# Filling, splitting and transposing in another order and on other engines at the start of an adaLN transformer block

### What is the reference?

```python
mod = (silu(c) @ wmod).reshape(4, 6, 1, -1)          # c: 4 x 256, wmod: 256 x 1536
sa, ca, ga, sb, cb, gb = (mod[:, i] for i in range(6))
h = layernorm(x) * (1 + ca) + sa                     # x: 4 x 256 x 256, fp32
q, k, v = h @ Wq + bq, h @ Wk + bk, h @ Wv + bv      # 256 x 256 each
a = softmax(q k^T / 16) per head (16 heads of 16)
x = x + guard(ga) * ((a @ v) @ Wo + bo)
h = layernorm(x) * (1 + cb) + sb
gates = softmax(top_k(h @ gate_kernel, 2))
x = x + guard(gb) * sum_e gates_e * ((silu(h @ w0_e) * (h @ w1_e)) @ wo_e)
```

### What does the change do?

- On GpSimd, the fill of `va` comes ahead of the first `rstd`, and the two fills of `ks` are gone from there. ScalarE makes them, by copying a broadcast one: the first ahead of the weights, the second after the modulation of sequence 0.
- The split of Wq, Wk, Wv, one instruction for all three on either engine, becomes one for each matrix, each with its own semaphore wait; VectorE's three are spread between its other steps.
- VectorE splits `hT` by halves (k = 0, 1), each after its own wait.
- TensorE makes the product for the modulation ahead of the transposes of sequence 0, and transposes the identity 24 times at the start and 12 times before the first projection; nobody reads those results.

```diff
--- before.py
+++ after.py
@@ -208,11 +208,12 @@
         x_in = [sem(f"x_in{b}") for b in range(B)]
         c_in = sem("c_in")
         wmod_in = [sem(f"wmod_in{i}") for i in range(2)]
-        wraw_in = [sem(f"wraw_in{i}") for i in range(2)]
+        wraw_in = [sem(f"wraw_in{i}") for i in range(4)]
         whi_ok = sem("whi_ok")
         small_in = sem("small_in")
         ident_ok = sem("ident_ok")
-        zero_ok = sem("zero_ok")
+        one_ok = sem("one_ok")
+        ks_ones_ok = sem("ks_ones_ok")
         ones_ok = sem("ones_ok")
         dve_chain = sem("dve_chain")
         pool_chain = sem("pool_chain")
@@ -326,7 +327,7 @@
                 else:
                     engine.wait_ge(k_out[p], unloaded(b))
                     if b < 2:
-                        engine.wait_ge(ones_ok, 2 + p)
+                        engine.wait_ge(ks_ones_ok, 1 + p)
                 for hp in range(2):
                     r = HR * hp + DH * row
                     src = scratch[b, kind].rearrange("(g h d) t -> h d g t", g=NG, h=2)[hp]
@@ -345,7 +346,7 @@
                              x[b].rearrange("(t p) d -> p t d", p=P)).then_inc(x_in[b], 16)
 
             def load_w(i, w):
-                sp.dma_start(w_raw[:, i], rows(w)).then_inc(wraw_in[i // 3], 16)
+                sp.dma_start(w_raw[:, i], rows(w)).then_inc(wraw_in[i], 16)
 
 
             sp.dma_start(cT_sb[:], rows(cT)).then_inc(c_in, 16)
@@ -408,7 +409,7 @@
             for i, (r, c) in ((GA, (32, 0)), (SBI, (32, D)), (CB1, (64, 0)), (GB, (64, D))):
                 sp.dma_start(mod_d[i], mrow[r:r + B, c:c + D]).then_inc(mod_out, 16)
             sp.wait_ge(mod_out, 64)
-            sp.wait_ge(wsplit_ok, 2)
+            sp.wait_ge(wsplit_ok, 4)
             for i in range(4):
                 sp.dma_start(gates[:, i], mod_d[i].partition_broadcast(P)).then_inc(gates_in, 16)
             for b in range(B):
@@ -489,6 +490,7 @@
                 ins.then_inc(pool_chain, 1)
                 pool.wait_ge(pool_chain, chain[0])
 
+            nc.gpsimd.memset(ones8[:], 1.0).then_inc(one_ok, 1)
             link(nc.gpsimd.memset(ident[:], 0.0))
             nc.gpsimd.affine_select(out=ident[:], in_=ident[:], compare_op=ALU.not_equal, fill=1.0, base=0,
                                     pattern=[[-1, P]], channel_multiplier=1).then_inc(ident_ok, 1)
@@ -502,11 +504,9 @@
                 stack_part(pool, third_in, b, ((qs, 1, 2), (ks, 2, 2)))
 
             link(nc.gpsimd.memset(mhalf[:], -0.5))
+            nc.gpsimd.memset(va[:], 1.0).then_inc(ones_ok, 1)
             rsqrt(0, 0)
-            nc.gpsimd.memset(va[:], 1.0).then_inc(ones_ok, 1)
             rsqrt(0, 1)
-            for p in range(2):
-                nc.gpsimd.memset(ks[:, p].bitcast(F32), 1.0).then_inc(ones_ok, 1)
 
 
             for t, pattern, base, mult in ((iota8[:], [[1, NE]], 0, 0), (region[:], [[B * L, NE]], 0, 0),
@@ -516,7 +516,6 @@
             nc.gpsimd.affine_select(out=upper[:], in_=upper[:], compare_op=ALU.is_gt, fill=0.0, base=0,
                                     pattern=[[1, P]], channel_multiplier=-1)
             nc.gpsimd.memset(info[:], 0)
-            nc.gpsimd.memset(ones8[:], 1.0)
             nc.gpsimd.memset(ones_bf[:], 1.0).then_inc(const_ok, 1)
             link(nc.gpsimd.memset(pad_info[:], 0))
             nc.gpsimd.iota(pad_info[:, :, TOK], [[0, NB]], base=B * L, channel_multiplier=1).then_inc(pad_ok, 1)
@@ -618,6 +617,11 @@
             act.wait_ge(c_in, 16)
             nc.scalar.activation(sc[:], cT_sb[:], ACT.Silu).then_inc(silu_ok, 1)
 
+            def fill_ks(i):
+
+                nc.scalar.activation(ks[:, i].rearrange("p g t -> p (g t)"), ones8[:, 0:1].broadcast_to([P, NG * L]),
+                                     ACT.Copy).then_inc(ks_ones_ok, 1)
+
             def modulate(b):
 
                 act.wait_ge(hT_ps, b + 1)
@@ -680,17 +684,23 @@
                 act.wait_ge(dlt_ok, b + 1)
                 nc.scalar.activation(edlt[:], dlt[:], ACT.Exp).then_inc(edlt_ok, 1)
 
-            act.wait_ge(wraw_in[0], 48)
-            nc.scalar.activation(whi[:, 0:3], w_raw[:, 0:3], ACT.Copy).then_inc(whi_ok, 1)
+            def split_weights(i):
+                act.wait_ge(wraw_in[i], 16)
+                nc.scalar.activation(whi[:, i], w_raw[:, i], ACT.Copy).then_inc(whi_ok, 1)
+
+            act.wait_ge(one_ok, 1)
+            fill_ks(0)
+            for i in range(3):
+                split_weights(i)
             modulate(0)
+            fill_ks(1)
             keep_qk(0)
             modulate(1)
             act.wait_ge(mod_ps, 2)
             for n in (1, 2):
                 nc.scalar.activation(mrow[32 * n:32 * n + B, :], ps_s[0][32 * n:32 * n + B].rearrange("p a b -> p (a b)"),
                                      ACT.Copy).then_inc(mrow23_ok, 1)
-            act.wait_ge(wraw_in[1], 16)
-            nc.scalar.activation(whi[:, 3], w_raw[:, 3], ACT.Copy).then_inc(whi_ok, 1)
+            split_weights(3)
             keep_qk(1)
             modulate(2)
             keep_qk(2)
@@ -820,11 +830,13 @@
                 last.then_inc(h1n_ok, 1)
 
             def split_h(b):
-                dve.wait_ge(hT_ok, KC * (b + 1))
                 if b:
                     dve.wait_ge(v_ps, b)
-                link(nc.vector.tensor_copy(hhi[:], hT[:]))
-                nc.vector.tensor_tensor(hlo[:], hT[:], hhi[:].bitcast(F32), ALU.subtract).then_inc(h_ok, 1)
+                for k in range(KC):
+                    dve.wait_ge(hT_ok, KC * b + k + 1)
+                    link(nc.vector.tensor_copy(hhi[:, k], hT[:, k]))
+                    last = nc.vector.tensor_tensor(hlo[:, k], hT[:, k], hhi[:, k].bitcast(F32), ALU.subtract)
+                last.then_inc(h_ok, 1)
 
             def keep_lo(b, i):
 
@@ -996,30 +1008,31 @@
                 nc.vector.tensor_copy(tblock_i[:, j], rows[0:1, 0:j.stop - j.start])
                 nc.vector.tensor_copy(texp_i[:, j], rows[0:1, P:P + j.stop - j.start]).then_inc(plan_ok, 1)
 
-            def split_weights(i, s):
+            def split_weights(i):
 
                 dve.wait_ge(whi_ok, i + 1)
-                nc.vector.tensor_tensor(wlo[:, s], w_raw[:, s], whi[:, s].bitcast(F32),
-                                        ALU.subtract).then_inc(wsplit_ok, 1)
+                nc.vector.tensor_tensor(wlo[:, i], w_raw[:, i], whi[:, i].bitcast(F32), ALU.subtract).then_inc(wsplit_ok, 1)
 
             dve.wait_ge(x_in[0], 16)
             variance(0, 0)
             normalise(0)
-            split_weights(0, slice(0, 3))
-
+
+            split_weights(0)
             dve.wait_ge(mod_ps, 1)
             nc.vector.tensor_copy(mrow[0:B, :], ps_s[0][0:B].rearrange("p a b -> p (a b)")).then_inc(mrow_ok, 1)
+            split_weights(1)
             dve.wait_ge(modT_ps, 1)
             nc.vector.tensor_copy(modT[:, 0:2, :], ps_s[1][:, 0, 0:2 * B].rearrange("p (j b) -> p j b", j=2))
             nc.vector.tensor_scalar(modT[:, 2:4, :], ps_s[1][:, 0, 2 * B:4 * B].rearrange("p (j b) -> p j b", j=2),
                                     1.0, None, ALU.add).then_inc(modT_ok, 1)
+            split_weights(2)
             split_h(0)
             dve.wait_ge(x_in[1], 16)
             variance(0, 1)
             normalise(1)
             keep_qkv(0)
             split_h(1)
-            split_weights(1, slice(3, 4))
+            split_weights(3)
             dve.wait_ge(x_in[2], 16)
             variance(0, 2)
             dve.wait_ge(x_in[3], 16)
@@ -1195,7 +1208,7 @@
             def project_part(b, n):
 
                 if n == 0:
-                    pe.wait_ge(wsplit_ok, 1)
+                    pe.wait_ge(wsplit_ok, 3)
                     pe.wait_ge(h_ok, b + 1)
                     if b >= 3:
                         pe.wait_ge(exp_ok, NG * (b - 2))
@@ -1293,7 +1306,7 @@
             def project_o(b):
                 pe.wait_ge(olo_ok, b + 1)
                 take_w()
-                pe.wait_ge(wsplit_ok, 2)
+                pe.wait_ge(wsplit_ok, 4)
                 for qt in range(QT):
                     for k in range(KC):
                         c = slice(P * qt, P * qt + P)
@@ -1349,8 +1362,13 @@
                 last.then_inc(rank_ps, 1)
                 w_reader[0] = (pos_ok, b + 1)
 
+            def keep_warm(n):
+
+                for _ in range(n):
+                    nc.tensor.transpose(ps_t[1][:, 1, 0:P], ident[:], ident[:])
+
             pe.wait_ge(ident_ok, 1)
-            h_columns(0)
+            keep_warm(24)
 
             def modulation(thirds):
 
@@ -1364,10 +1382,12 @@
             pe.wait_ge(silu_ok, 1)
             pe.wait_ge(wmod_in[0], 16)
             modulation((0,))
+            h_columns(0)
             pe.wait_ge(mrow_ok, 1)
             for j in range(4):
                 last = nc.tensor.transpose(ps_s[1][:, 0, B * j:B * j + B], mrow[0:B, P * j:P * j + P], ident[0:B, 0:B])
             last.then_inc(modT_ps, 1)
+            keep_warm(12)
             project(0)
             h_columns(1)
```

### What did one profiled run look like?

One profiled execution on the slowest core, in us unless ns is written; L12 is line 12 of the kernel. 1 busy time (PEld: TensorE's weight loads), 2 busy tenths in 40 slices (PEclk: granted clock), 3 DMA queues, 4 the chain that ended last, 5 costly groups with the idle time before them and its releaser, 6 DMA issues.

```text
span 353.3 us, 5183 instructions
## 1 busy us (share of the span) xinstructions
PE 254.7 (72%) x1492; PEld 191.9 (54%) x1493; DVE 218.6 (62%) x461; ACT 136.0 (38%) x206; POOL 126.1 (36%) x126
## 2 busy tenths in 40 slices
PE   0596386787696439798744588799999999999300
PEld 0185274456564226455423466688888888888200
DVE  4487458763558425853576479778777777874132
ACT  2224112353054205243604275555755665662100
POOL 4073200008301330104131423665665565574311
PEclk9969657596668655855975598999999999999955
DMA  7619995599920990007060540324323423432262
GB/s 225 222 58 188 212 120 139 185 322 275 329 76 30 133 254 36 2 32 242 30 231 11 163 164 3 44 49 62 49 42 60 60 36 56 60 43 36 29 181 71
DMA packets 38548, 40.27 MB, mean 114 GB/s; under 512 B 10768, under 2 KB 31904, under 8 KB 38528
## 3 DMA queue, kind: packets, MB, share of 16 engines
q1 hardware_dynamic: 32512, 30.81, 32.2%
q0 software_dynamic: 6016, 9.21, 15.6%
HBM read 29.08 MB, written 10.80 MB: 113 GB/s over the span
## 4 chain that ended last, share of the span: by engine, by line
DMA 42%; PE 23%; DVE 15%; issue 9%; SPq 4%; POOL 2%; ACT 2%; POOLq 0%; DVEq 0%; ACTq 0%
DMA mixture_sums<-ys,ets 27%; DMA ks<-qk_scratch 8%; PE ps_s L1233 4%; PE ps_pv L1271 4%; DVE mx L859 3%; PE ps_t L1183 3%; PE ps_t L1258 3%; SPq L333 3%; DMA xg<-h_rows,etg 2%; DVE h1n L818 2%; PE ps_w L1183 2%; PE ps_w L1280 1%; DMA acc<-mixture_sums 1%; DMA routed<-info,slot 1%; DVE stats L807 1%
## 5 line engine op out<-in xcount | busy, mean ns | idle before, releaser
L583 POOL DMA_INDIRECT mixture_sums<-ys,ets x23 | 47.1, 2048 | 41.8 <-DMA mixture_sums<-ys,ets 41.5
L1105 DVE TENSOR_TENSOR elo<-w,ehi 128x1024 fp32r<-128x1024 f32 x46 | 55.8, 1220 | 8.0 <-ACT ehi L735 6.9
L859 DVE TENSOR_REDUCE mx<-ps_s 128x2 f32<-128x512 f32 x64 | 41.1, 685 | 27.3 <-PE ps_s L1233 27.2
L655 ACT ACTIVATE probs<-ps_t 128x1024 f32<-128x1024 f32 x32 | 31.9, 1026 | 45.6 <-PE ps_t L1258 45.5
L735 ACT ACTIVATE ehi<-w 128x1024 fp32r x46 | 46.0, 1055 | 0.8 <-issue 0.8
L1233 PE MATMUL ps_s<-ks,qs 48*128 48x256 f32 x128 | 26.5, 404 | 26.6 <-DMA ks<-qk_scratch 16.3
L1463 PE MATMUL ps_s<-wex,iT 128*128 x184 | 43.7, 380 | 0.9 <-DVE iT L1090 0.9
L1183 PE MATMUL ps_t<-ehi,xhi 128*128 128x512 f32 x92 | 39.2, 426 | 0.2 <-DVE xlo L1095 0.2
L1183 PE MATMUL ps_t<-ehi,xlo 128*128 128x512 f32 x92 | 37.2, 404 | 0.0
L1183 PE MATMUL ps_t<-elo,xhi 128*128 128x512 f32 x92 | 37.0, 402 | 0.0
L1233 PEld LDWEIGHTS ps_s<-ks,qs 48*128 48x128 f32 x128 | 18.9, 267 | 32.7 <-DVE mx L859 12.3
(11 more groups left out here) (173 smaller groups left out, 439.2 us busy)
## 6 DMA issues: line engine op xcount, KB each, us to landing
w<-L_ffn_w_kernel SPq DMA_DIRECT2D x16, 512.0 KB, 7.8
qk_scratch<-qk SPq DMA_DIRECT2D x16, 256.0 KB, 4.1
wex<-L_ffn_wo_kernel SPq DMA_DIRECT2D x8, 512.0 KB, 5.7
qs<-qk_scratch SPq DMA_DIRECT2D x16, 128.0 KB, 6.7
ks<-qk_scratch SPq DMA_DIRECT2D x16, 128.0 KB, 9.3
gates<-mod_scratch SPq DMA_DIRECT2D x4, 512.0 KB, 5.8
wmod_sb<-L_wmod SPq DMA_DIRECT2D x3, 512.0 KB, 5.8
mixture_sums<-h2T SPq DMA_DIRECT2D x1, 1152.0 KB, 5.0
```

Source lines behind the costliest of these rows:

```text
L583: nc.gpsimd.indirect_dma_start(out=acc_d, out_offset=bass.IndirectOffsetOnAxis(ap=ets[par][:, TOK:TOK + 1], axis=0), in_=ys[par][:], in_of ...
L655: nc.scalar.activation(probs[:, g % 4], ps_t[g % 2][:], ACT.Exp, scale=1.0 / DH).then_inc(exp_ok, 1)
L859: nc.vector.reduce_max(mx[:, b % 2, qt, NG * hp + 2 * gg:NG * hp + 2 * gg + 2], ps_s[hp][:], AX.X).then_inc(mx_ok, 1)
L1105: nc.vector.tensor_tensor(elo[par][:, k, :], w01[:, bass.ds(e, 1), k, :].rearrange("p e f -> p (e f)"), ehi[par][:, k, :].bitcast(F32), AL ...
```

### How fast was the old version?

| | before |
|---|---|
| median of 3 runs | 354.93 us (351.76 to 355.87) |
| the profiled execution: its time, its span | 355.01 us, 353.3 us |
| busy: PE, DVE, ACT, POOL | 72%, 62%, 38%, 36% of the span |
| mean granted clock of TensorE | 0.805 of full speed |
| chain that ended last, by engine | DMA 42%, PE 23%, DVE 15%, issue 9%, POOL 2% |
| its largest links | `mixture_sums` 27%, `ks<-qk_scratch` 8%, `ps_s` 4% |

### Faster or slower?

The kernel now needs 3.0% less time.

The changed kernel takes 346.34 us (median of 4 runs, 341.01 to 347.58) beside 353.93 us for the kernel before (4 runs, 351.76 to 355.87). The ratio is 0.970, 95% interval 0.961 to 0.979: faster by 3.0%. The ratio rests on two of the changed kernel's four runs, 345.32 and 341.01 us, since the other two, 347.35 and 347.58 us, were set aside as disturbed.

A forecast was written before the change was run, and what follows sets the result against it. The prediction took the start to be bound by one chain through four engines, ending with q and k's trip through DRAM. Gains of 3.6 + 1.0 + 3.0 = 7.6 us, less 0.7, left 6.9: 348.0 us, between 344.5 and 352.5.

The forecast's parts named there:

- The slow normalising pairs: Normalising on VectorE: pairs of 3.04 and 3.92 us beside GpSimd fills, undisturbed about 0.8; moving the fills gives 2.2 and 3.1.
- The start of the product for the modulation: Kernel start, TensorE: product starts when the 24 identity transposes end, 7.0 instead of 10.66 us; 3.6 earlier, including the first 2.2.
- The clock: Product for the modulation: if the added work has raised the clock by then, its 3.47 us shrink; counted as 1.0 us.
- The second leg: Ahead of the low parts of q and k: faster first projection (2.5 us) beside second normalising pair (3.1), together 3.0 us.
- What happens behind the first score: After the stack of sequence 0: everything waits by semaphores, so the gain carries through, less 0.7 us for later collisions.
- The way to the other side: Attention: extra early TensorE work costs clock later, two stretches at half clock, about 5 us each, ending at 358 us.

### Why was the prediction right in its direction and wrong in its size?

The prediction was 348.0 us, between 344.5 and 352.5, a gain of 6.9 us. The first comparison has 346.34 us by the median and a ratio of 0.970, which makes 344.3 us of the 354.93: outside the range, by 0.2 us. The same kernel, compared again, gave 0.982 and 346.32 against 352.67 us, a gain of 6.35; 0.982 makes 348.5 us of the 354.93, nearly the forecast.

**The main cause.** The kernel is faster because its start is one chain, and the change cuts it: the first attention score begins at 30.4 and 31.9 us in two profiles instead of 40.2. Three things do it, each taken back alone. Without the 36 identity transposes the first score begins at 35.6 us, and the ratio to the kernel before is 1.000 (0.994 to 1.007), with executions from 345.87 to 361.21 us. With the old order and the weights split in one piece it begins at 34.5 us. With the fills back on GpSimd it begins at 33.8 us, with a ratio of 0.988. Against 30.4 us these losses add up to 12.6 us for a gain of 9.7, as happens where parts lie side by side as much as one behind the other. Which of the three is largest is not settled. The transposes are, by the first score and by the median (4.2 us against 1.9 for each of the others). But ahead of the loads that fill the stack of sequence 0, where the low parts of k are done, the fills cost most: 4.4 us, against 3.5 for the transposes and 3.4 for the order and the split. The loads behind that point differ by more than this from profile to profile. Nor does the whole time follow the first score closely: without the transposes it begins 4.6 us earlier than in the kernel before at a ratio of 1.000, and with only the fills moved 1.6 us earlier at 0.990 (0.981 to 0.999).

**The slow normalising pairs: right.** The prediction laid 2.2 and 3.1 us to fills that GpSimd made at the same time. The pairs went from 3.04 and 3.92 us to 0.73 and 0.74, and went back to 3.04 and 3.92 when the fills were put back. The first instruction of a pair ends 0.1 us after the fill, and the second takes its normal 0.4, so one is held up until the fill is over and not slowed in part. The Trainium skill ("SBUF — State Buffer", the section on who interferes with whom) has a VectorE instruction in a mode that uses two ports, which `tensor_scalar` can enter, contend with GpSimd: whoever issues first has the shared pair of ports for its whole instruction, and the other blocks. The trace agrees, with 2.65 us of fill and 2.73 us for the instruction beside it. At the second pair the instruction waited 3.60 us, through two fills of 1.80 us in a row, though only the first of them had been issued before it.

**The start of the product for the modulation: right, a little small.** Forecast 3.6 us earlier, measured 4.05 (10.66 to 6.61), since the 24 identity transposes end at 6.6 us and not at the 7.0 estimated.

**The clock: the first step that was mis-sized.** The prediction counted 1.0 us for a product of the modulation that runs faster, as an uncertain gain. It shrank from 3.47 to 1.88 us, that is 1.6. Here the granted clock, 1.00 in both profiles at that time, tells nothing; the durations do: half the pace before, the full one (2.4 GHz) after 5 us of transposes. The Trainium skill ("TensorE: Matmul & The Clock Gate", the section on the HAM clock gate) has half rate as the default state, which activity releases. At the start the traces agree, with 3.47 us for the product ahead of any long work and 1.88 behind it. In the attention activity alone did not release it: from 36 to 48 us TensorE of the changed kernel counts as busy for 12.0 of 12 us, and the granted clock stays at 0.50.

**The second leg: right in its size.** The first projection at full clock and the second normalising pair, side by side, were to give 3.0 us ahead of the low parts of q; from the end of the product to the low parts of q it is 9.84 us before and 6.47 after, a gain of 3.4. The terms 3.6, 1.0 and 3.0 were 4.05, 1.6 and 3.4, or 9.0 us instead of 7.6 at the low parts of q (23.97 to 14.96 us).

**What happens behind the first score: the step that failed.** The prediction let everything that the start gains be carried to the end, since all that follows waits by semaphores, and took off 0.7 us for collisions. The runs show neither. In the first profile 9.7 us at the first score become 10.1 at the end, 0.4 more; in the second 8.3 become 6.8, 1.5 less. Of the 3.2 us between the 6.9 forecast and the 10.1 of the first profile, 2.1 come ahead of the first score and 1.1 behind it. Three things of more weight than 0.7 us act there.

First, both kernels wait for the stack with TensorE idle (7.6 us before, 6.5 after) and begin the first score at half clock. The kernel before gets the full clock back after 11 us and needs 18.4 us to the first transposed maxima; the changed kernel does not get it back in 33 us and needs 20.6 us, in both profiles: 2.2 us given back. Why the clock comes back so differently stays open.

Second, the first gather is issued about 2 us sooner after the routing begins in every profile of the changed kernel and of the variants made from it (10.4 to 10.8 us, against 12.7 before). The prediction had nothing there, and the cause stays open. From the routing to the end the first profile gains 2.5 us, 2.0 of them here; the second gains 0.2, since it loses 1.7 us again on one expert tile at a granted clock of 0.75.

Third, the transfers and the attention differ from run to run by as much as the terms of the sum. The load of `ks` that ends the stack of sequence 0 took 8.91 and 10.07 us in two profiles of the same kernel, and 6.33 to 11.49 over all. The stretch of attention took 136.3 to 143.8 us, by and large less where the mean granted clock was higher (0.73 and 0.65 at these two ends).

**The range.** The start was put 1.4 us too low (7.6 for 9.0), and behind it 0.7 was taken off for 2.2 given back at the clock and 2.5 or 0.2 won behind the routing. In the second profile these errors nearly cancel, which is luck, and both medians (346.34, 346.32) lie well inside the range. The ratio of 0.970 rests on two runs, one of them 341.01 us; the low end should have left room for a kernel whose runs are 4 to 7 us apart with nothing changed. What made that run so fast was not seen: its trace was not kept, and of its clock only the mean is known, 0.806 against 0.797.

**The way to the other side** (extra work on TensorE early costs clock later, to 358 us) did not come to that size; the 2.2 us up to the first maxima are the loss of clock that did come. The clock stood at half from the first score to the first maxima in the changed kernel and in those with its fills or its order put back, which all have the identity transposes, but also in the kernel before with only the fills moved, which has none. The changed kernel without its transposes got the full clock back 13 us behind its first score. Whether the transposes bring the long stay on remains open.

### What carries over to other kernels?

- A short VectorE instruction that takes 3 us once and 0.4 us elsewhere is worth a look at what GpSimd does at that moment: move its fills to where VectorE is idle, or to ScalarE, whose two fills of 2048 columns took 1.9 us each here and were done before its next input was there.
- Where TensorE waits for loads at the start, work on data that is at hand costs nothing but the delay of what it holds up (0.65 us here) and can save several times that (5.1 and 3.7 us at the first score). In the next wait of the same kernel the same trick bought nothing: the clock fell in the next stretch in which TensorE was often idle.
- A split instruction that waits for the last of three loads also holds up what stands behind it on its engine: with one for all three the copy of the modulation began at 11.9 us, 2.2 us after the product that it copies was done.

### What did the runs show of the hardware that was not expected?

- The granted clock in the profile reads 1.00 from the beginning to the first recorded change, also where the durations are those of half rate: the four matmuls of the product for the modulation take 3.47 to 3.57 us in the three kernels without identity transposes and 1.88 to 1.98 us in those with them, at a recorded 1.00 in each. In the changed kernel without the transposes, matmuls of the projection start 0.21 us apart until 18.2 us and 0.12 us apart from then on, with 1.00 throughout.
- The load of `ks` that ends the first stack took 6.33 to 11.49 us for the same bytes. It is on the chain, and a producer that is 3.3 us earlier got only 1.6 us of it.
- One VectorE instruction can wait through two GpSimd instructions in a row: 3.60 us beside two fills of 1.80 us, of which only the first was issued before it.
- TensorE at half clock stayed there for 33 us with work in most of them, 12.0 of 12 us at one place, while in the kernel before the clock came back after 11 us of much the same work (0.50 for 11.0 us, then 0.96).
